# Four conditioned transformer layers on eight cores: a new order for the first loads, presets and unread products

## The diff under test

- The tail of the modulation product contracts 17 rows instead of 128, so the tail tile is no longer cleared.
- SyncE issues the condition, the first half of layer 0's modulation weights and their tail, then the QKV weights; `x` is issued by ScalarE's queue.
- ScalarE writes the presets (unit columns of the values, pads of the keys, ones in `hT_tail`, the cleared tail of layer 1) with activations; VectorE clears layer 0's tail; GpSimd clears the pads of all four `q_parts`.
- TensorE waits for the tile `nothing` alone, runs 34 bf16 products on it, and waits for `presets` at the first QKV product.
- The plan's input times are lowered, and unread products are counted only from the planned start of the first step.

```diff
-INPUTS_AT = {("qkv", 0, 0): 9.0, **{("var", 0, t, 0): 7.2 for t in range(NT)}}
-for l, at in enumerate((8.5, 15.0, 22.0, 95.0)):
+INPUTS_AT = {("qkv", 0, 0): 6.3, **{("var", 0, t, 0): 4.2 for t in range(NT)}}
+for l, at in enumerate((5.4, 12.0, 19.0, 95.0)):
...
+UNREAD_FIRST = 34
...
-    counts, recent, end = {}, [], 0.0
+    counts, recent, end = {}, [], begun[steps[0], "PE"]
...
-            sp.dma_start(X[:], a["x"]).then_inc(x_in, 16)
             load_ada_half(sp, 0, 0)
-            sp.wait_ge(tails_cleared, 1)
+            load_ada_tail(sp, 0)
+            sp.wait_ge(first_tail_cleared, 1)
             load_qkv(sp, 0)
+            load_ada_half(sp, 0, 1)
             sp.dma_start(small[:], a["small"]).then_inc(small_in, 16)
-            sp.wait_ge(ada_cleared, 1)
-            load_ada_tail(sp, 0)
-            load_ada_half(sp, 0, 1)
             load_ada(sp, 1)
...
+            pe.wait_ge(nothing_made, 1)
+            for n in range(UNREAD_FIRST):
+                pe.matmul(ps[:, OUTB, tile_cols(n % NG)], nothing[:], nothing[:], start=True, stop=True)
             pe.wait_ge(ident_made, 2)
-            pe.wait_ge(presets, 1)
-            for g in range(NG):
-                pe.matmul(ps[:, OUTB, tile_cols(g)], nothing[:], nothing[:], start=True, stop=True)
...
-                    two(ps[:, ACTB, 0:3 * C], sB[:, 0], sB[:, 1], ada[l][:, cols],
-                        ada_tail[l][:, cols]).then_inc(mods_psum, 1)
+                    two(ps[:, ACTB, 0:3 * C], sB[:, 0], sB[0:ONE + 1, 1], ada[l][:, cols],
+                        ada_tail[l][0:ONE + 1, cols]).then_inc(mods_psum, 1)
...
+                        if l == 0:
+                            pe.wait_ge(presets, 1)
                         pe.wait_ge(qkv_in[l], 48)
...
+            act.dma_start(X[:], a["x"]).then_inc(x_in, 16)
+            act.wait_ge(nothing_made, 1)
+            fill(flat(hT_tail), 1.0)
             act.wait_ge(c_in, 16)
             act.activation(sT[:], cT[:, 0:2], ACT.Exp, scale=-1.0).then_inc(silu_exp, 1)
-            act.wait_ge(presets, 1)
+            fill(W[1]["tail"][:], 0.0).then_inc(second_tail_cleared, 1)
+            zeros = nothing[:, 0:H]
+            for m in v_unit:
+                act.activation(m[:, :, :, HD], nothing[:, 0:NT * H].rearrange("p (t h) -> p t h", t=NT), ACT.Copy, bias=1.0)
+            for m in k_parts2:
+                for cols, value in ((slice(PAIRS, MROW), 0.0), (slice(KROWS, P), 0.0), (MAXC, -1.0)):
+                    width = cols.stop - cols.start
+                    last = act.activation(m[:, :, cols], zeros.unsqueeze(2).broadcast_to([P, H, width]), ACT.Copy, bias=value)
+            last.then_inc(presets, 1)
...
-            dve.memset(ada_rest[:], 0.0).then_inc(ada_cleared, 1)
-            dve.memset(nothing[:], 0.0)
-            dve.memset(v_unit[0][:, :, :, HD:HD + 1], 1.0)
+            dve.memset(nothing[:], 0.0).then_inc(nothing_made, 1)
+            dve.memset(W[0]["tail"][:], 0.0).then_inc(first_tail_cleared, 1)
+            dve.memset(half[:], -0.5)
             dve.wait_ge(silu_exp, 1)
...
-            dve.memset(half[:], -0.5)
-            dve.memset(hT_tail[:], 1.0)
-            for m in k_parts2:
-                dve.memset(m[:, :, PAIRS:MROW], 0.0)
-                dve.memset(m[:, :, MROW + 2:P], 0.0)
-                last = dve.memset(m[:, :, MAXC], -1.0)
-            last.then_inc(presets, 1)
-            dve.memset(q_parts4[0][:, :, PAIRS:P], 0.0).then_inc(pads_written, 1)
             dve.wait_ge(x_in, 16)
```

More of the change, by code:

```diff
@@ L579, in build @@
         w_in = [sem(f"w{l}_in") for l in range(LAYERS)]
-        tails_cleared, ada_cleared = sem("tails_cleared"), sem("ada_cleared")
+        first_tail_cleared, second_tail_cleared = sem("first_tail_cleared"), sem("second_tail_cleared")
         qkv_scaled = sem("qkv_scaled")
         out_stored = sem("out_stored")
-        ident_made, pool_presets, presets = sem("ident_made"), sem("pool_presets"), sem("presets")
+        ident_made, pool_presets, presets, nothing_made = (sem(n) for n in ("ident_made", "pool_presets", "presets", "nothing_made"))
         silu_exp, silu_ready = sem("silu_exp"), sem("silu_ready")
@@ L700, in _ @@
             sp.dma_start(cT[:], a["cond"]).then_inc(c_in, 16)
-            sp.dma_start(X[:], a["x"]).then_inc(x_in, 16)
             load_ada_half(sp, 0, 0)
-            sp.wait_ge(tails_cleared, 1)
+            load_ada_tail(sp, 0)
+            sp.wait_ge(first_tail_cleared, 1)
             load_qkv(sp, 0)
+            load_ada_half(sp, 0, 1)
             sp.dma_start(small[:], a["small"]).then_inc(small_in, 16)
-            sp.wait_ge(ada_cleared, 1)
-            load_ada_tail(sp, 0)
-            load_ada_half(sp, 0, 1)
             load_ada(sp, 1)
             load_rest(sp, 0)
-            sp.wait_ge(tails_cleared, 2)
+            sp.wait_ge(second_tail_cleared, 1)
             load_qkv(sp, 1)
@@ L715, in _ @@
             load_ada(sp, 2)
-            sp.wait_ge(pads_written, 2)
+            sp.wait_ge(pads_written, 1)
+            sp.wait_ge(presets, 1)
             for n, step in enumerate(order["SP"]):
@@ L947, in _, with fill @@
         def _(act):
+            def fill(out, value):
+                zeros = nothing[:, 0:1].broadcast_to([P, out.shape[-1]])
+                return act.activation(out, zeros, ACT.Copy, bias=value)
+            act.dma_start(X[:], a["x"]).then_inc(x_in, 16)
+            act.wait_ge(nothing_made, 1)
+            fill(flat(hT_tail), 1.0)
             act.wait_ge(c_in, 16)
             act.activation(sT[:], cT[:, 0:2], ACT.Exp, scale=-1.0).then_inc(silu_exp, 1)
-            act.wait_ge(presets, 1)
+            fill(W[1]["tail"][:], 0.0).then_inc(second_tail_cleared, 1)
[7 more added lines that the diff above has]
+            last.then_inc(presets, 1)
             for step in order["ACT"]:
@@ L1309, in signal @@
                 pool.wait_ge(s, value)
-            signal(pool.memset(W[0]["tail"][:], 0.0), tails_cleared, 1)
             for n, m in enumerate((ident, identb)):
@@ L1315, in _ @@
                                           pattern=[[-1, P]], channel_multiplier=1), ident_made, n + 1)
-            for m in q_parts4[1:]:
+            for m in q_parts4:
                 last = pool.memset(m[:, :, PAIRS:P], 0.0)
@@ L1319, in _ @@
             link(pool.memset(one[:], 1.0))
-            signal(pool.memset(W[1]["tail"][:], 0.0), tails_cleared, 2)
             def preset():
@@ L1326, in preset @@
                 link(pool.memset(hid[FR:FR + 1, :, FC - 1], 1.0))
-                link(pool.memset(v_unit[1][:, :, :, HD:HD + 1], 1.0))
                 for e in range(1, NE):
@@ L1360, in _ @@
                     preset()
-                    signal(pool.memset(W[MOE]["tail"][:], 0.0), tails_cleared, 3)
+                    link(pool.memset(W[MOE]["tail"][:], 0.0))
                     load_qkv(pool, MOE)
```

## What the kernel has to compute

```
ada = silu(c) @ W_ada + b_ada            # c: one condition of 144 values per sequence
shift_msa, scale_msa, gate_msa, shift_mlp, scale_mlp, gate_mlp = split(ada, 6)
h = layernorm(x) * (1 + scale_msa) + shift_msa
qkv = h @ W_qkv + b_qkv                  # 16 heads of 9
x = x + gate_msa * (softmax(q k^T / 3) v @ W_proj + b_proj)
h = layernorm(x) * (1 + scale_mlp) + shift_mlp
x = x + gate_mlp * (gelu(h @ W_fc1 + b_fc1) @ W_fc2 + b_fc2)
```

## The kernel as it stood

| | before |
|---|---|
| time, median of 2 runs | 456.24 us (456.14 to 456.34) |
| profiled execution, its own time | 456.22 us |
| its span, slowest core (core 6) | 454.1 us |
| spans of the 8 cores | 448.6 to 454.1 us |
| TensorE busy | 395.6 us (87%) |
| VectorE, ScalarE, GpSimd busy | 288.0, 280.7, 109.2 us |
| chain that ended last, by engine | TensorE 59%, VectorE 26%, ScalarE 8% |

### Profiler output for the unedited kernel

One profiled execution on the slowest core, in us unless ns is written; L12 is line 12 of the kernel. 1 busy time (PEld: TensorE's weight loads), 2 busy tenths in 40 slices (PEclk: granted clock), 3 DMA queues, 4 the chain that ended last, 5 costly groups with the idle time before them and its releaser, 6 DMA issues.

```text
span 454.1 us, 11401 instructions; the slowest of 8 cores (448.6 to 454.1 us)
## 1 busy us (share of the span) xinstructions
PE 395.6 (87%) x4464; PEld 290.9 (64%) x4464; DVE 288.0 (63%) x886; ACT 280.7 (62%) x553; POOL 109.2 (24%) x127
## 2 busy tenths in 40 slices
PE   3697899999888799998997789999999998897875
PEld 3364666767566465675665565688678787685654
DVE  7478889678654598876743678964793433327641
ACT  1346578887753468787794277796787771524552
POOL 5145400127266570002022220000052020200200
PEclk9999899999999699999999989999999999898999
DMA  7500100004362622000714720000007020040000
GB/s 175 168 1 1 38 3 2 27 21 97 62 127 57 122 89 49 1 1 1 128 34 93 94 48 1 3 1 1 1 1 95 3 48 1 0 48 1 3 2 7
DMA packets 41503, 18.82 MB, mean 41 GB/s; under 512 B 38935, under 2 KB 40101, under 8 KB 41434
## 3 DMA queue, kind: packets, MB, share of 16 engines
q1 hardware_dynamic: 40202, 13.40, 16.2%
q0 software_dynamic: 1248, 4.69, 4.5%
HBM read 8.57 MB, written 0.07 MB: 19 GB/s over the span
## 4 chain that ended last, share of the span: by engine, by line
PE 59%; DVE 26%; ACT 8%; issue 5%; DMA 1%; POOL 0%; DVEq 0%; ACTq 0%; POOLq 0%; SPq 0%
DVE mx L1140 11%; PE ps L785 9%; PE ps L872 7%; PE ps L786 7%; PE ps L931 7%; PE ps L856 6%; PE ps L822 6%; PE ps L762 4%; PE ps L846 3%; PE ps L942 3%; PE ps L944 3%; ACT probs L964 2%; PE ps L781 1%; DVE q_parts L1154 1%; DVE q_parts L1155 1%
## 5 line engine op out<-in xcount | busy, mean ns | idle before, releaser
L1140 DVE TENSOR_REDUCE mx<-ps 128x1 f32<-128x512 f32 (+1 forms) x208 | 127.1, 644 | 35.4 <-PE ps L822 34.7
L964 ACT ACTIVATE probs<-ps 128x512 f32<-128x512 f32 x208 | 115.9, 595 | 18.8 <-PE ps L856 16.2
L822 PE MATMUL ps<-k_rows,q_rows 96*128 96x512 bf16 (+1 forms) x208 | 70.3, 381 | 8.7 <-DVE mx L1140 5.8
L1338 POOL TENSOR_TENSOR rstd<-var,half 128x1 f32<-128x1 f32 x29 | 16.1, 556 | 248.0 <-DVE var L1207 217.1
L872 PE MATMUL ps<-probs,v_unit 128*10 128x128 f32 x1664 | 58.2, 273 | 0.3 <-ACT probs L964 0.3
L785 PE MATMUL ps<-hT,main 128*128 128x128 f32 (+1 forms) x250 | 51.8, 289 | 2.0 <-ACT hT_tail L986 1.3
L856 PE MATMUL ps<-q_rows,k_rows 128*128 128x128 bf16 x576 | 48.5, 219 | 1.3 <-ACT probs L964 0.8
L786 PE MATMUL ps<-hT_tail,tail 128*128 128x128 f32 (+1 forms) x250 | 48.2, 275 | 0.0
L856 PEld LDWEIGHTS ps<-q_rows,k_rows 128*128 128x128 bf16 x576 | 37.6, 98 | 15.6 <-ACT probs L964 5.9
L872 PEld LDWEIGHTS ps<-probs,v_unit 128*10 128x10 f32 x1664 | 38.8, 91 | 11.8 <-issue 4.5
L1343 POOL TENSOR_TENSOR hrstd<-hvar,half 128x16 f32<-128x16 f32 x13 | 37.9, 2915 | 31.0 <-DVE hvar L1272 21.7
(11 more groups left out here) (182 smaller groups left out, 607.1 us busy)
## 6 DMA issues: line engine op xcount, KB each, us to landing
main<-in_main SPq DMA_DIRECT2D x2, 720.0 KB, 7.8
main<-in_main POOLq DMA_DIRECT2D x4, 333.5 KB, 3.6
main<-in_main POOLq DMA_DIRECT2D x4, 333.0 KB, 3.6
ada<-in_ada SPq DMA_DIRECT2D x6, 216.0 KB, 5.3
main<-in_main POOLq DMA_DIRECT2D x2, 360.0 KB, 4.6
main<-in_main SPq DMA_DIRECT2D x2, 216.0 KB
main<-in_main POOLq DMA_DIRECT2D x2, 216.0 KB, 3.9
ada<-in_ada POOLq DMA_DIRECT2D x2, 216.0 KB, 2.9
```

What stands on the lines that cost most here:

```text
L822: pe.matmul(bank[:, 0:width], q_rows[0:MROW, h, tile_cols(t)], keys[0:MROW, h, 0:width], start=True, stop=True).then_inc(max_psum, 1)
L964: act.activation(flat(probs[:, n % RING]), ps[:, KEYB + bank % 2], ACT.Exp).then_inc(key_read, 1)
L1140: dve.tensor_reduce(mx[:, t, part, step[3]:step[3] + 1], scores[:, 0:width], AX.X, ALU.max).then_inc(max_read, 1)
```

## On the chip

New time over old: 1.0124, so slower.

The changed kernel is slower. The median of its runs is 462.92 us beside 456.14 us for the kernel before on the same chip, and the ratio of the two is 1.0124, with a 95% interval of 1.0091 to 1.0158. (The ratio leaves disturbed runs out of both sides, two of the changed kernel at 466.25 and 488.26 us and one of the kernel before at 478.78 us, so it is smaller than that of the medians.) The time now also varies: the other runs lie between 457.43 and 463.93 us, those of the kernel before between 455.42 and 456.34 us.

What follows compares the result with a forecast made beforehand. In the first 12 us TensorE was taken as bound by its own preparation; starting the first modulation product 4.6 to 5.4 us sooner should reach the end: 456.2 - 5.2 = 451.0 us, range 448.2 to 453.6.

Steps and rivals of the forecast that it cites:

- The first modulation product would begin at 6.0 to 6.8 us instead of 11.44: On TensorE in the first 12 us: the first modulation product starts 4.6 to 5.4 us sooner.
- the unread products end near 5 us: Head of TensorE: 34 unread products run from about 1.6 us and end between 5 and 6.6 us.
- the activated condition is there by then: Input of the first modulation product: written at 5.1 us, or near 6.4 with another table load.
- the weights land near 6.3 us: First half of layer 0's modulation weights: leaves one issue earlier, near 1.2 us, and lands near 6.3 us.
- second table load on ScalarE: Possible cost of the fill ahead of the exponential: activated condition near 6.4 us instead of 5.1.
- The 18 matmuls of the identity ahead of it: On TensorE before the first modulation product: they take 4.15 us and go with the change.
- What follows is an unbroken chain, so the shift reaches the end: Behind the first modulation product: TensorE is busy 313 of the last 354 us, so 5.2 us should come off the total.
- The rest of the change costs nothing: Presets on ScalarE, 17 rows, load order: the forecast set no price on them.
- The strongest way to the other side: Last 354 us: new step order or lower clock costs over 2%, 7 us or more; 458 us; no separate chance given.

## Review

### Why the prediction was wrong

The forecast was 451.0 us (448.2 to 453.6); the kernel became 1.24% slower, 462.92 us by the median. The main cause is TensorE's clock in the first 30 us. The change starts TensorE on 34 unread products at 1.0 us and ends them at 4.8 us; then, on the slowest core, it waits 1.2 us for weights, runs the first modulation product, and waits 3.7 us more. Five of eight cores had not been granted the full clock by then and got it only at 19 to 30 us; the other three had it for 3.4 us and lost it again. At the half clock a modulation product of two instructions takes 1.65 us instead of 0.89 us. The first input is turned at 12.2 to 13.7 us on the eight cores, still ahead of the 14.3 to 15.2 us of the kernel before; but from there to the first score maximum, the first row maximum that VectorE takes in layer 0, the changed kernel needs 28.2 to 33.7 us where the kernel before needs 25.0 us on every core. The slowest core reached it at 46.2 us instead of 40.2 us, and behind it both kernels take 414 us. With TensorE merely kept busy by more unread products around the first modulation product, and nothing else altered, the kernel took 458.0 us and the ratio fell from 1.0124 to 1.0036. An order of VectorE that did not fit the earlier product added to it, as told below.

Point by point:

- **The first modulation product would begin at 6.0 to 6.8 us instead of 11.44.** It did, at 5.9 to 6.7 us. That the unread products end near 5 us, that the activated condition is there by then, and that the weights land near 6.3 us, held within some tenths. There was no second table load on ScalarE. The inputs were not there as long before 11.44 us as the forecast had it, as it left out the tail of the weights: with the 18 matmuls taken out of the kernel before, the product waited for that tail until 8.3 to 9.3 us.
- **The 18 matmuls of the identity ahead of it were counted as 4.15 us of delay.** This step failed. They were also what raised the clock: in the kernel before, every core was granted the full clock between 10.2 and 12.0 us, at the end of that stretch, and kept it until 45 us. With these matmuls alone taken out of the kernel before, the first product started some 2 us earlier, six of the eight cores were granted the full clock only at 20 to 21 us, and the kernel took 457.7 us, 1.0035 of its time with them. The Trainium skill says in "TensorE: Matmul & The Clock Gate", Part 1, "the default state is throttled, and activity releases the throttle"; the trace agrees, with a modulation product of 1.65 us on a core that had not been granted the full clock and 0.89 us on one that had.
- **What follows is an unbroken chain, so the shift reaches the end.** This failed as well. VectorE's order has the scaling of QKV weights and gains ahead of the pick of the first modulation (the diagonal that it takes from the product). Before, both had run by 10.2 us, when the product had not even started; after, they waited for DMA until 8.1 and 9.1 us on the slowest core, while the product was done at 7.85 us and its pick came at 10.34 us. With the pick put first and nothing else altered the kernel took 457.9 us (ratio 1.0034). The wait costs in two ways. It is an idle stretch on TensorE, and it delays the chain itself: with TensorE kept busy, on cores that kept the full clock, putting the pick first and cutting the unread products behind the first modulation from 64 to 24 brings the first score maximum from 37.9 to 38.1 us to 36.0 to 36.6 us. Of these 1.7 us an estimated 0.4 to 1.0 us is due to the 64 products, which ran on past the step that TensorE was waiting for; the wait has the rest. With the old 18 matmuls put back into the changed kernel, all eight cores were granted the full clock near 6 to 8 us and lost it 3.4 us later, with that gap still there; it took 461.0 us.
- **The rest of the change costs nothing.** Presets on ScalarE, 17 rows and the load order had no price in the forecast, and no run isolated them. For the 17 rows the traces show one. From the start of the second modulation product to the next turned tile TensorE takes 2.90 us with a tail of 128 rows and 3.30 us with one of 17, at the full clock, and the same again one tile later. That is 0.8 of the 1.1 us by which a core at the full clock is slower from the first turned input to the first score maximum (26.1 us against 25.0). Still, with TensorE kept busy and the pick first, all of this in place, the kernel took 455.5 us (ratio 0.9971), and with one more gap of 2 us filled 453.5 us (ratio 0.9945). Cores that kept the clock then had their first score maximum 3 to 4 us ahead of the kernel before. So at least that much of the gain had been there to be had.
- **The strongest way to the other side was named as a new order or a lower clock, with 458 us.** The clock it was, but at the other end: it was looked for in the last 354 us, where it is 0.98 before and after. The order did not change at all; the input times moved the plan as a whole.

What stays open: 2.5 us between the best of these kernels and the forecast. About 1.1 us of it stands in front of the first score maximum, most of it at the 17-row products. Later falls of the clock, which come at other places on each core, take part of it (one core had 1.00 and another 0.97 between 100 and 165 us, with spans of 448.4 and 452.9 us); the rest was not followed. Nor was it tried what the tail of 128 rows would give back, or why a gap of 2 us lowers the clock on some cores and not on others.

### What to carry to other kernels

Before unread matmuls are taken away, look at what clock the products behind them ran at: they are a cost only if something else keeps TensorE busy until the real work comes, without a gap. When the head of a chain is moved forward by 5 us, every in-order step that used to be finished "long before" has to be read again for what it waits for, as two small loads did here. A product over fewer rows need not be a shorter one: read in the trace what it takes. With eight cores and the slowest counting, a front that leaves the clock to chance shows first as scatter between cores and runs.

### What the runs showed of the hardware

There the duration of a product of known size tells the clock. "Don't fully trust per-event HAM data", says the Trainium skill in "TensorE: Matmul & The Clock Gate", Part 1, Seeing it yourself; no run here shows a record that was wrong, only the column ahead of the first one misleads.

With the pick first and 56 unread products at the head, TensorE idled for 1.97 us, waiting for ScalarE, on all eight cores at nearly the same time, up to 17.8 to 18.5 us. The four cores that had risen to the full clock between 5.2 and 5.6 us fell to the half clock behind it, at 18.8 to 19.3 us; those that had risen at 4.0, 5.9 or 6.8 us did not, and with that gap filled none fell there. In the kernel with more unread products but VectorE's old order, the same gap ended at 19.8 to 20.6 us: the three cores that had risen at 3.7 to 4.2 us fell, the five that had risen at 4.5 to 5.0 us did not. And behind 34 bf16 products in a row, 3.81 us on most cores, three cores of eight rose by 5 us; with 56 in a row all eight rose by 7 us.

A modulation tail of 17 rows among products of 128 rows took longer than one of 128 rows, at the full clock: 3.30 against 2.90 us for the stretch around it. The load of the 17-row weights starts only with its product (13.03 us for a product at 13.04 us), that of the 128-row weights ahead of it (17.76 us for a product at 18.12 us).
